# A five-layer graph convolution: the node phase reordered and the source sums copied out in two parts

## The diff under test

Edge phase: the last one-hot tile's twelve products are ordered so that the six of the first half of `ps_feat` end first; VectorE copies the halves with two copies, and the first two transposes wait for the first copy only. Node phase: all carries' products run before the groups, ScalarE copies them to a new tile `brought`, and VectorE adds `no_carry` to all of it in one operation; then each group is merged from that tile. The `w_self` products of a group are issued ahead of it, into a cleared `ps_out`, and the `w_agg` products add to them. The mean is subtracted in one operation in place of two. ScalarE writes the first bf16 part by a second silu, and the other two parts are made half by half. The indirect transfers of the last rows, in the conv layers and in the last layer, run over 128 partitions in place of 125 (`end_row` is padded with zeros). The store of the features is over 112 + 13 partitions before and after.

```diff
     def lift(self, pe, nc, ps_feat, hots, parts, c, k):
 
         pe.wait_ge(self.picked, c + 2)
-        for a in range(NA):
+        def product(a, s, q, side):
+            at = (side * 2 + q) * SPAN
+            return nc.tensor.matmul(ps_feat[side * D:(side + 1) * D, q, 0:SPAN], parts[:, a, s, :],
+                                    hots[:, (k * NA + a) % RING, at:at + SPAN],
+                                    start=(a == 0 and s == 0), stop=(a == NA - 1 and s == 2))
+
+        for a in range(NA - 1):
             pe.wait_ge(self.hot_made, c * NA + (a + 1))
             for s in range(3):
                 for q in range(2):
                     for side in range(2):
-                        at = (side * 2 + q) * SPAN
-                        ins = nc.tensor.matmul(ps_feat[side * D:(side + 1) * D, q, 0:SPAN], parts[:, a, s, :],
-                                               hots[:, (k * NA + a) % RING, at:at + SPAN],
-                                               start=(a == 0 and s == 0), stop=(a == NA - 1 and s == 2))
+                        ins = product(a, s, q, side)
             ins.then_inc(self.hot_used, 1)
+        pe.wait_ge(self.hot_made, c * NA + NA)
+        for q in range(2):
+            for s in range(3):
+                for side in range(2):
+                    ins = product(NA - 1, s, q, side)
+            ins.then_inc((self.first_lifted, self.hot_used)[q], 1)
 
     def hold_lifted(self, dve, nc, ps_feat, feat, c):
+        dve.wait_ge(self.first_lifted, c + 1)
+        nc.vector.tensor_copy(feat[:, 0, :], ps_feat[:, 0, 0:SPAN]).then_inc(self.first_held, 1)
         dve.wait_ge(self.hot_used, c * NA + (NA + RING))
-        nc.vector.tensor_copy(feat[:], ps_feat[:, :, 0:SPAN]).then_inc(self.picked, 1)
+        nc.vector.tensor_copy(feat[:, 1, :], ps_feat[:, 1, 0:SPAN]).then_inc(self.picked, 1)
 
     def stand(self, pe, nc, feat, ps_rows, ident, c):
 
-        pe.wait_ge(self.picked, c + 3)
+        pe.wait_ge(self.first_held, c + 1)
         pe.wait_ge(self.stood_read, c + 1)
         flat = feat[:].rearrange("p q e -> p (q e)")
         for j in range(HALVED):
+            if j == SPAN // P:
+                pe.wait_ge(self.picked, c + 3)
             ins = nc.tensor.transpose(ps_rows[:, j * P:(j + 1) * P], flat[:, j * P:(j + 1) * P], ident[:])
         ins.then_inc(self.stood, 1)
...
-    def add(self, dve, nc, ps_carry, agg, big, no_carry, i, L):
-        v = nc.vector
+    def take(self, act, nc, ps_carry, brought, i, L):
+        a0, n = pieces(NA, TG)[i]
+        act.wait_ge(self.brought, L * NGT + i + 1)
+        nc.scalar.activation(brought[:, a0:a0 + n, :], ps_carry[0:NB, i % 2, 0:n * P].rearrange("p (a f) -> p a f", f=P),
+                             ACT.Copy).then_inc(self.taken, 1)
+
+    def add(self, dve, nc, ps_carry, agg, i, L):
         a0, n = pieces(NA, TG)[i]
         dve.wait_ge(self.brought, L * NGT + i + 1)
         got = ps_carry[0:NB, i % 2, 0:n * P].rearrange("p (a f) -> p a f", f=P)
         at = slice(a0, a0 + n)
-        v.tensor_tensor(agg[:, at, D:P], agg[:, at, D:P], got[:, :, D:P], ALU.add
-                        ).then_inc(self.taken, 1 if big is not None else 2)
-        if big is not None:
-
-            v.tensor_tensor(big[:, at, :], got[:, :, 0:D], bc(no_carry[:, at].unsqueeze(2), [NB, n, D]),
-                            ALU.add).then_inc(self.taken, 1)
-        dve.wait_ge(self.taken, L * (self.READS * NGT) + self.READS * (i + 1))
+        nc.vector.tensor_tensor(agg[:, at, D:P], agg[:, at, D:P], got[:, :, D:P], ALU.add).then_inc(self.taken, 1)
+        dve.wait_ge(self.taken, L * NGT + i + 1)
...
         no_carry = sb("no_carry", [NB, NA])
-        end_row = sb("end_row", [NB, NA], I32)
+        end_row = sb("end_row", [P, NA], I32)
...
-            agg = sb("agg", [NB, NA, 2 * D])
+            agg_all = sb("agg", [P, NA, 2 * D])
+            agg = agg_all[0:NB, :, :]
...
-                    big = sb("big", [NB, NA, D])
+                    brought = sb("brought", [NB, NA, 2 * D])
...
                                 for a in range(a0, a0 + n):
-                                    pool.indirect_dma_start(agg[:, a, :], None, scan_rows,
+                                    pool.indirect_dma_start(agg_all[:, a, :], None, scan_rows,
                                                             bass.IndirectOffsetOnAxis(ap=end_row[:, a:a + 1], axis=0)
...
+                            def centre(at):
+
+                                total, part = stat[:, 0, at], y[:, at, :]
+                                link(v.tensor_reduce(total, part, AX, ALU.add))
+                                link(v.scalar_tensor_tensor(out=part, in0=bc(total.unsqueeze(2), list(part.shape)),
+                                                            scalar=-1.0 / D, in1=part, op0=ALU.mult, op1=ALU.add))
+
                             def finish(h):
 
                                 at = halves[h]
+                                part = y[:, at, :]
                                 norm.scale(dve, nc, link, y[:], L * 2 + h, at)
-                                link(v.tensor_tensor(y[:, at, :], y[:, at, :],
-                                                     bc(vecs[:, 1, :].unsqueeze(1), [NB, at.stop - at.start, D]), ALU.mult))
-                                v.tensor_tensor(y[:, at, :], y[:, at, :], res[:, at, :], ALU.add).then_inc(silu_in, 1)
+                                link(v.tensor_tensor(part, part, bc(vecs[:, 1, :].unsqueeze(1), list(part.shape)), ALU.mult))
+                                v.tensor_tensor(part, part, res[:, at, :], ALU.add).then_inc(silu_in, 1)
+
+                            def split(h):
+
+                                at = halves[h]
+                                dve.wait_ge(silu_out, L * 5 + (h + 3))
+                                link(v.tensor_tensor(scratch[:, at, :], hl[:, at, :], parts[:, at, 0, :], ALU.subtract))
+                                link(v.tensor_copy(parts[:, at, 1, :], scratch[:, at, :]))
+                                link(v.tensor_tensor(parts[:, at, 2, :], scratch[:, at, :], parts[:, at, 1, :], ALU.subtract))
+
+                            dve.wait_ge(fix.taken, L * NGT + NGT)
+                            link(v.tensor_tensor(brought[:, :, 0:D], brought[:, :, 0:D],
+                                                 bc(no_carry[:].unsqueeze(2), [NB, NA, D]), ALU.add))
 
                             for i, (a0, n) in enumerate(groups):
                                 at = slice(a0, a0 + n)
                                 dve.wait_ge(ends_got[i], L * (16 * n) + 16 * n)
-                                fix.add(dve, nc, ps_carry, agg, big, no_carry, i, L)
-
+                                v.tensor_tensor(agg[:, at, D:2 * D], agg[:, at, D:2 * D], brought[:, at, D:2 * D],
+                                                ALU.add).then_inc(merged, 1)
+                                v.tensor_tensor(agg[:, at, 0:D], agg[:, at, 0:D], brought[:, at, 0:D],
+                                                ALU.max).then_inc(merged, 1)
+                                dve.wait_ge(merged, L * (2 * NGT) + (2 * i + 2))
                                 v.tensor_tensor(agg[:, at, D:2 * D], agg[:, at, D:2 * D],
                                                 bc(in_share[:, at].unsqueeze(2), [NB, n, D]), ALU.mult).then_inc(agg_ready, 1)
-                                link(v.tensor_tensor(agg[:, at, 0:D], agg[:, at, 0:D], big[:, at, :], ALU.max))
                                 v.tensor_tensor(agg[:, at, 0:D], agg[:, at, 0:D],
                                                 bc(has_in[:, at].unsqueeze(2), [NB, n, D]), ALU.mult).then_inc(agg_ready, 1)
                                 if i:
@@ -1278,19 +1314,18 @@
 
                                 if i == FIRST:
                                     dve.wait_ge(added, L * NGT + FIRST)
-                                    norm.centre(nc, link, y[:], halves[0])
+                                    centre(halves[0])
                                 elif i == FIRST + 1:
                                     norm.variance(nc, link, y[:], scratch[:], halves[0])
                                 elif i == FIRST + 2:
                                     finish(0)
                             with_bias(NGT - 1)
                             dve.wait_ge(added, L * NGT + NGT)
-                            norm.centre(nc, link, y[:], halves[1])
+                            centre(halves[1])
                             norm.variance(nc, link, y[:], scratch[:], halves[1])
                             finish(1)
-
-                            dve.wait_ge(silu_out, L * 3 + 2)
-                            source_rows.split_rows(dve, nc, hl[:], parts, scratch[:], L + 1)
+                            for h in range(2):
+                                split(h)
                             dve.sem_inc(stepped, 1)
                             assert link.n == per, (link.n, per)
 
@@ -1302,19 +1337,22 @@
```

(69 more changed lines are left out.)

## What the kernel has to compute

```python
def _layernorm(x, axis=-1, eps=1e-05): ...
# _L2_gnn_ref, the third of four graph layers (the change acts here and in one gather of the fourth)
def layer_norm(x, g, b):
    m = jnp.mean(x, axis=-1, keepdims=True)
    v = jnp.var(x, axis=-1, keepdims=True)
    return (x - m) * jax.lax.rsqrt(v + EPS) * g + b

def sage_conv(x, src, dst, n_nodes, wl, bl, wr):
    xj = x[src]
    deg = jax.ops.segment_sum(jnp.ones((src.shape[0], 1), x.dtype), dst, num_segments=n_nodes)
    amax = jax.ops.segment_max(xj, dst, num_segments=n_nodes)
    amax = jnp.where(deg > 0, amax, jnp.zeros_like(amax))
    amean = jax.ops.segment_sum(xj, dst, num_segments=n_nodes) / jnp.maximum(deg, 1.0)
    agg = jnp.concatenate([amax, amean], axis=-1)
    return agg @ wl.T + bl + x @ wr.T

x_res = x @ adapter_w.T + adapter_b
h = sage_conv(x, src, dst, n, conv_wl[0], conv_bl[0], conv_wr[0])
h = jax.nn.silu(layer_norm(h, ln_g[0], ln_b[0]) + x_res)
for i in range(1, 5):
    h_res = h
    h = sage_conv(h, src, dst, n, conv_wl[i], conv_bl[i], conv_wr[i])
    h = jax.nn.silu(layer_norm(h, ln_g[i], ln_b[i]) + h_res)
# reference(): 3125 nodes, 103125 edges sorted by dst, 64 features
x = _layernorm(x + _L0_gnn_ref(...), axis=-1)   # gated mean over edges
x = _layernorm(x + _L1_gnn_ref(...), axis=-1)   # edge features summed by node, two products
x = _layernorm(x + _L2_gnn_ref(...), axis=-1)   # five sage_conv layers, then an MLP
x = _layernorm(x + _L3_gnn_ref(...), axis=-1)   # relu(x[src] + edge_attr @ W) summed by node, MLP, batch norm
```

## Where the time went without the edit

| stretch (us from the start) | length | PE busy | DVE busy | POOL busy | granted clock |
|---|---|---|---|---|---|
| 2100 to 2770, edge phase | 670 | 622.78 | 624.55 | 508.41 | 1.00 |
| 2770 to 2852, node phase | 82 | 47.36 | 40.98 | 31.24 | 0.58 |
| 2870 to 3540, next edge phase | 670 | 634.12 | 627.46 | 517.33 | 1.00 |

### Its profile

The page is one execution under the profiler, slowest core; times in us unless marked ns, Lnnn a source line. Parts: engine busy times, 40 slices in busy tenths (PEclk is TensorE's granted clock), DMA queues, the critical chain, the costliest instruction groups (busy, mean ns, idle before and its releaser), DMA issues. The chain is left out here.

```text
span 7023.0 us, 153375 instructions
## 1 busy us (share of the span) xinstructions
PE 4787.8 (68%) x58704; PEld 4063.1 (58%) x58704; DVE 5188.1 (74%) x10261; ACT 2625.4 (37%) x1616; POOL 4902.4 (70%) x4182
## 2 busy tenths in 40 slices
PE   5121112111159997899969998899969997588895
PEld 5121112111147776677757776677757776588884
DVE  8555555555159997899969997899969997666663
ACT  0122222211015554355535554455535554233231
POOL 4588888888617776677757776677757775277773
PEclk9555555555569999899979998899979997688875
DMA  5566666666413333233323333233323332122230
GB/s 236 100 102 105 93 93 102 104 94 94 62 37 111 121 121 105 78 119 111 121 62 121 120 119 98 86 111 121 119 64 121 119 111 93 33 77 76 77 80 26
DMA packets 439125, 691.07 MB, mean 98 GB/s; under 512 B 215328, under 2 KB 320828, under 8 KB 418008
## 3 DMA queue, kind: packets, MB, share of 16 engines
q0 software_dynamic: 231696, 178.11, 16.9%
q1 hardware_dynamic: 180948, 214.85, 11.6%
q10 hardware_dynamic: 26382, 296.81, 10.7%
HBM read 298.07 MB, written 391.20 MB: 98 GB/s over the span
## 5 line engine op out<-in xcount | busy, mean ns | idle before, releaser
L232 POOL DMA_INDIRECT sage_edges_got<-h_rows,all_index x2550 | 2633.7, 1033 | 1095.5 <-issue 1084.8
L282 PE MATMUL sage_edges_ps_feat<-sage_edges_hots,all_parts 125*64 125x320 bf16 x45000 | 3123.7, 300 | 141.8 <-DVE sage_edges_hots L254 141.3
L282 PEld LDWEIGHTS sage_edges_ps_feat<-sage_edges_hots,all_parts 125*64 125x64 bf16 x45000 | 2530.8, 110 | 711.9 <-DVE sage_edges_hots L254 192.0
L254 DVE TENSOR_SCALAR sage_edges_hots<-all_picked_src,all_node_id 125x1280 bf16<-125x1280 f16 x3750 | 1886.9, 566 | 132.3 <-PE sage_edges_ps_feat L282 71.4
L929 POOL DMA_INDIRECT table<-scatter_sums,scatter_to_row x810 | 1371.6, 1693 | 312.2 <-issue 191.9
L232 POOL DMA_INDIRECT last_edges_got<-h_rows,all_index x630 | 609.5, 967 | 325.8 <-issue 325.8
L883 PE MATMUL scatter_ps_pick<-all_curv_part,scatter_turned_hot 125*128 125x25 bf16 x2430 | 70.1, 182 | 1030.2 <-DVE scatter_turned_hot L782 1030.2
L1138 ACT ACTIVATE sage_edges_both<-sage_run_max 128x1728 f32<-128x1728 f32 x150 | 497.8, 3319 | 675.7 <-DVE sage_run_max L1170 662.6
L1141 ACT ACTIVATE sage_edges_both<-sage_run_sum 128x1728 f32<-128x1728 f32 x150 | 495.6, 3304 | 495.7 <-DVE sage_run_sum L1170 495.7
L883 PEld LDWEIGHTS scatter_ps_pick<-all_curv_part,scatter_turned_hot 125*128 125x128 bf16 x2430 | 67.1, 104 | 1035.8 <-DVE scatter_turned_hot L782 1035.8
L1170 DVE TENSOR_TENSOR_SCAN sage_run_sum<-sage_edges_mask_sum,sage_edges_ps_work 128x1792 f32<-128x1792 bf16 x150 | 582.9, 3886 | 5.1
(11 more groups left out here) (311 smaller groups left out, 4888.6 us busy)
## 6 DMA issues: line engine op xcount, KB each, us to landing
scan_rows<-sage_edges_both ACTq DMA_DIRECT2D x150, 1728.0 KB
all_picked_src<-by_tile SPq DMA_DIRECT2D x180, 320.0 KB
sage_edges_got<-h_rows,all_index POOLq DMA_INDIRECT x2550
first_rows<-prep_zero SPq DMA_DIRECT2D x30, 877.5 KB
scatter_filled<-first_rows SPq DMA_DIRECT2D x30, 877.5 KB, 16.3
scatter_tile_src<-by_tile SPq DMA_DIRECT2D x30, 864.0 KB
scatter_rows<-in_edge SPq DMA_DIRECT2D x30, 864.0 KB, 10.0
sum_rows<-last_edges_both ACTq DMA_DIRECT2D x30, 864.0 KB
```

What stands on the lines that cost most here:

```text
L232: pool.indirect_dma_start(got[:, k, i, :], None, rows, bass.IndirectOffsetOnAxis(ap=index[:, k, i:i + 1], axis=0)).then_inc(self.gathered[ ...
L254: nc.vector.tensor_scalar(hots[:, (k * NA + a) % RING, :], tile_src[0:NB, k, PICKED - self.xt:PICKED, :].rearrange("b t e -> b (t e)"), no ...
L282: ins = nc.tensor.matmul(ps_feat[side * D:(side + 1) * D, q, 0:SPAN], parts[:, a, s, :], hots[:, (k * NA + a) % RING, at:at + SPAN], start ...
```

## Expected

The prediction took alternating TensorE and VectorE chains to bound the edge phase and TensorE the node phase from the third group. 66 + 25 + 5 = 96 us gave 6921, shaded to 6928 us, range 6890 to 6975.

## Timing with the edit

The kernel now needs 1.2% less time.

Four runs of the kernel after took 6921.56 to 6943.46 us, median 6933.59, against a median of 7017.58 for four runs of the kernel before: ratio 0.988 with a 95% interval of 0.9862 to 0.9897, or 84 us less.

A forecast was written before the change was run, and what follows sets the result against it.

The forecast's parts named there:

- 0.45 us a chunk in the edge phase, 66 us: Edge phase: copying by halves lets TensorE start the next chunk about 0.45 us sooner, for 150 chunks, 66 us.
- 25 us from the node phases: Node phases: net 4 us a layer from the groups plus 1 us from the tail, 25 us for five layers.
- The first group: Node phase: it starts some 5 us later, waiting for all carries, their copies and a 1.8 us addition.
- The last part: Tail of the node phase: shorter centring and one cast less save 1 us a layer.
- The mis-sized term: Node phase: a group falls from 7.3 us to about 5.9 us, with carries out of the loop.
- the wider transfers matter only in the last layer: Transfers over 128 partitions take nearer 1.03 us than 1.2; on the path only at the last layer, about 5 us.
- the way to slower: Edge phase: VectorE alone bounds chunks, 0.16 us more work times 150; node phase 5 us later; about 7066 us; slower 0.03.

## Afterwards

### Why the prediction was right in its total and wrong in its parts

The forecast was 6928 us as 66 us from the edge phase, 25 from the node phases and 5 from the last layer, 96 in all and shaded to 89; the kernel took 6933.6 us, 84 us less than before. By the profiles the edge phase gave 16 us, the five node phases about 65 and the last layer about 4. That the total held is luck: the edge phase fell short by 50 us and the node phases gave 40 more.

**The main cause of the gain is the node phase of the five conv layers.** From the last chunk of a layer to the first of the next it takes 110.7 us instead of 123.7, 13.1 us a layer, because TensorE goes from group to group (four tables of nodes each) in 4.8 us instead of 7.3, and the transfers of the nodes' last rows keep up. With the edge phase's part alone the kernel is 0.48% faster (6989.4 us, a ratio of 0.9952); the joined kernel is 1.2% faster.

**Wrong: 0.45 us a chunk in the edge phase, 66 us.** The mechanism was right in its local terms. Half a copy of the products out of PSUM was put at 0.49 us and takes 0.48; the next chunk's products were to start 0.45 us sooner after the last, and they do by 0.38 to 0.49 us (1.62 us before; 1.24 and 1.13 in two chunks after). (0.45 us for 150 chunks is 67.5 us, not 66; nothing hangs on it.) The step that failed is the claim that products, copy and transposes alone close the chunk, with VectorE as the only other limit. GpSimd issues 17 indirect transfers a chunk with a fixed 0.30 us between them and never waits: 17 x 1.334 = 22.68 us before, 17 x 1.326 = 22.55 us after. The chunk moved only as the transfers themselves became shorter, by 0.11 us, 15.6 us in all (0.19 us a chunk with the halves alone). With 16 transfers a chunk in both kernels, the same change is worth 0.49 us a chunk (22.51 to 22.02), the whole kernel is 6853.4 us, and GpSimd shows waits where it had none. So the term was sized right for a chain that had just met another limit of almost equal length: with 16 transfers the old kernel's chunk falls only from 22.70 to 22.51 us.

**Wrong: 25 us from the node phases.** The first group was to start 5 us later, as it now waits for all carries (what a node's edges bring over from earlier partitions). That was right: the first turn (transpose) of a group's rows comes 17.2 us after the phase's start instead of 12.3, 4.9 us later. The last part, a shorter centring and one cast less, was right too: from the last group's bias to the end of the split into parts it is 13.8 us instead of 14.8, the forecast's 1 us. The mis-sized term is the group: 5.9 us forecast, 4.8 measured. Each of the eight products had been charged its old 0.61 us, though the new order puts the four old-feature (`w_self`) products in one run and the four aggregate (`w_agg`) ones in the next. In such a run a product takes 0.47; it is each change between 128 and 64 rows of weights that costs, 0.19 us. With only that order changed in the kernel before, it took 6994.9 us, a ratio of 0.9959, 29 us less, a group 6.1 us, and the stretch between two layers fell from 123.7 to 118.5 us (5.2 us in each of five layers is 26 us). With the two kinds still alternating in most places but no product adding to columns just written, it took 7007.9 us and a group 6.9 us, so the alternation is the cause. For the rest of the step from 7.3 to 4.8 us the trace fits what was argued: the carries' 1.7 to 1.9 us are no longer in the loop, and self products run beside ScalarE's copy; no run changes one of these alone. In sum the six steps from group to group gave 15.1 us a layer where about 9 were forecast, the late start took 5.0, and the stretch behind the last group's turn gave 2.0. Another 1.0 us lies ahead of the phase's first transfer; it was not forecast, and its cause is not shown.

**Wrong: the wider transfers matter only in the last layer.** The transfers of the last rows run over 128 partitions in place of 125, and that was counted in the last layer alone. One takes 0.944 us in place of 1.199, less than the 1.03 that was forecast. With a group at 5.9 us against the old transfers' 6.0 this would nearly have held. At 4.8 they are on the path: with 125 partitions put back in the kernel after it took 6965.2 us, its group 5.99 us, VectorE waiting 4.10 us for rows. By the profiles that is 3.4 us in each of the four stretches between layers, and in the last layer the 25 transfers last 5.9 us longer; the whole span is 22.7 us longer, where 5 had been counted for all of it.

**Not met: the way to slower.** The case for a slower kernel (7066 us) assumed that VectorE bounds the chunk and that the late start is never made up. VectorE does work more (two copies of 0.48 instead of one of 0.82), but with 16 transfers the chunk falls to 22.02 us in spite of that work; and the late start is made up by the third group, with 3.0 and 2.5 us gained in two steps.

### What to carry to other kernels

Before summing a chain, look at every engine's gaps, not only at its busy share: when the idle time before each instruction is the same short one all through the loop (here 0.30 us, named "issue"), and none is a wait for another engine, that engine has no slack, even at 77% busy. The mean from start to start times the issues of a loop proves nothing, as over whole loops it always gives the loop's length. When two limits lie within 1% of each other, what one change gives to one of them shows only together with a change to the other; here one transfer fewer a chunk raised the worth of the change from 0.11 to 0.49 us. And keep small f32 products with the same number of weight rows together, then look at once for what sets the pace next.

### What the runs showed of the hardware that was not expected

- Alternating f32 products with 128 and with 64 rows of weights costs about 0.19 us a change at the lower granted clock (7.29, 6.92 and 6.14 us a group with 8, 6 and 2 changes). At the higher level a product took 0.36 us alternating in the kernel before (granted clock 0.97 over 2796 to 2802 us) and 0.25 us in a run, with the four products of a kind kept together (eight passes in 1.01 us, granted 1.00). The Trainium skill, "TensorEngine Tiling (Array Packing)", Key Properties, says that changing the tiling mode drains TensorE; the cost per change, whatever the columns written, would fit that. Whether products with 64 rows are such a mode no run here shows.
- An indirect transfer of one table's last rows (128 f32 a row) over 128 partitions takes GpSimd 0.944 us, over 125 partitions 1.199 us, and lands in 2.5 instead of 3.4 us. The Trainium skill, "DMA: Bandwidth & Descriptors", "Why a DMA increments its semaphore by 16 and not by 1", says that a transfer gets the largest number of engines up to 16 that divides the slowest dimension of both its access patterns, and gives 16 for a tile of 128 partitions. As an estimate by that rule, 125 partitions would get 5. The shorter landing agrees in direction, though up to 0.26 of the 0.9 us may be the shorter instruction itself; the number of engines is not shown here.
- An indirect transfer of the edge phase (128 partitions, 64 f32 a row) takes 0.94 to 0.95 us while VectorE scans and mostly 1.11 while it writes one-hot tiles. The Trainium skill, "SBUF — State Buffer", "Who interferes with whom", says that VectorE in a two-port mode, which `tensor_scalar` can enter, and GpSimd shut each other out of a shared pair of ports for a whole instruction, whichever comes second waiting. The trace agrees in direction: a transfer is 0.16 us longer beside `tensor_scalar` instructions of 0.57 us. That these run in such a mode is not shown here.
- The fixed 0.30 us between one transfer and the next stood in the edge phases (128 partitions) and in the node phases, at 125 partitions as at 128.
